# Squaring the keys in two halves, and moving one residual add from GpSimd to VectorE

**Trace summary.** How to read it: one execution, slowest core, us unless ns; L and a number is a source line. 1 busy time by engine, 2 the same in 40 slices (tenths; PEclk the granted TensorE clock), 3 DMA queues, 4 the chain that set the end, 5 groups by cost and what they waited for, 6 DMA issues and landing times.

```text
span 4026.0 us, 33769 instructions; the slowest of 8 cores (4007.0 to 4026.0 us)
## 1 busy us (share of the span) xinstructions
PE 2628.5 (65%) x11368; PEld 1145.1 (28%) x11368; DVE 1067.4 (27%) x1881; ACT 1095.2 (27%) x1714; POOL 224.0 (6%) x60
## 2 busy tenths in 40 slices
PE   0000019999787778988778888777847787425544
PEld 0000004444333333433333333333323333112221
DVE  0006201111033322233332233332223444302122
ACT  0003100000045333454433454533441222101111
POOL 0000000000000000000000000000001111103323
PEclk9999999999888888988888988888977777667777
DMA  9998780010200111100011110011033333442332
GB/s 130 132 171 287 211 152 37 37 41 38 67 18 11 27 27 27 27 23 14 18 27 27 27 26 15 13 27 27 6 113 102 111 109 115 116 91 85 95 84 94
DMA packets 351211, 282.25 MB, mean 70 GB/s; under 512 B 321090, under 2 KB 321090, under 8 KB 337474
## 3 DMA queue, kind: packets, MB, share of 16 engines
q1 hardware_dynamic: 273220, 204.59, 17.5%
q0 software_dynamic: 3072, 41.94, 7.7%
q10 hardware_dynamic: 74752, 33.57, 3.4%
HBM read 191.92 MB, written 117.44 MB: 77 GB/s over the span
## 4 chain that ended last, share of the span: by engine, by line
PE 51%; DVE 10%; ACT 9%; another core or an unknown queue 7%; ACTq 5%; POOL 5%; DMA 4%; issue 4%; SPq 4%; DVEq 0%; POOLq 0%
PE ps_b L362 11%; PE ps_v L264 11%; PE ps_b L380 6%; PE ps_b L523 6%; PE ps_b L528 6%; PE ps_b L481 5%; ACTq L803 4%; PE ps_c L702 3%; ACT P_sb L492 3%; DVE bn6b L638 2%; DVE t L410 2%; DMA xln_h<-xlnb 2%; SPq L220 2%; ACT kT L370 2%
## 5 line engine op out<-in xcount | busy, mean ns | idle before, releaser
L492 ACT ACTIVATE P_sb<-ps_b,negb 128x512 bf16<-128x512 f32 (+3 forms) x1280 | 686.5, 642 | 107.3 <-PE ps_b L481 105.1
L523 PE MATMUL ps_b<-P_sb,v_sb 128*128 128x512 bf16 (+3 forms) x1280 | 459.3, 360 | 64.5 <-DVE P_sb L500 50.8
L264 PE MATMUL ps_v<-wv_all,xT 128*128 128x512 bf16 x2048 | 444.5, 380 | 47.0 <-DMA wv_all<-wv_r 47.0
L362 PE MATMUL ps_b<-xT,wkh 128*128 128x512 bf16 x2048 | 447.1, 380 | 22.8 <-DMA wkh<-wk_bf 22.8
L528 PE MATMUL ps_b<-P_sb,ones_sq 128*128 128x512 bf16 (+3 forms) x1280 | 454.0, 359 | 0.0
L481 PE MATMUL ps_b<-qT,kT 128*128 128x512 bf16 (+3 forms) x1280 | 429.7, 364 | 6.6 <-DVE negb L456 6.6
L824 PE MATMUL ps_c<-big,qTj 128*128 128x512 bf16 x1024 | 239.8, 399 | 286.7 <-DMA qTj<-q_h 286.7
L236 PE MATMUL ps_v<-bv_sb,ones_f 1*128 1x512 f32 x8 | 7.2, 1072 | 541.0 <-DMA xT<-xln_h 541.0
L380 PE MATMUL ps_b<-xT,wqh 128*128 128x512 bf16 x1024 | 259.9, 421 | 81.0 <-ACT kT L370 81.0
L264 PEld LDWEIGHTS ps_v<-wv_all,xT 128*128 128x128 bf16 x2048 | 200.9, 98 | 291.7 <-issue 51.6
L362 PEld LDWEIGHTS ps_b<-xT,wkh 128*128 128x128 bf16 x2048 | 199.9, 98 | 263.1 <-issue 26.6
(11 more groups left out here) (75 smaller groups left out, 1682.4 us busy)
## 6 DMA issues: line engine op xcount, KB each, us to landing
xin<-x_seq SPq DMA_DIRECT2D x48, 1024.0 KB, 8.1
xln_h<-xlnb ACTq DMA_DIRECT2D x32, 512.0 KB, 8.5
v_nat<-vout SPq DMA_DIRECT2D x32, 512.0 KB, 2.6
v_sb<-v_nat SPq DMA_DIRECT2D x512, 32.0 KB, 1.9
x_h<-x1b SPq DMA_DIRECT2D x16, 1024.0 KB, 3.9
x1c<-x_h SPq DMA_DIRECT2D x16, 1024.0 KB, 7.5
out<-att SPq DMA_DIRECT2D x16, 1024.0 KB, 4.8
wq_bf<-wq_r POOLq DMA_DIRECT2D x1, 8192.0 KB, 88.0
```

What stands on the lines that cost most here:

```text
L264: tmm = P.do("tensor", lambda t, par=par, kc=kc, ncc=ncc, st=st: t.matmul(ps_v[:, par * 4 + ncc, :], xT[:, kc, st * 128:(st + 1) * 128], w ...
L362: tmm = P.do("tensor", lambda t, par=par, kc=kc, nc8=nc8: t.matmul(ps_b[:, nc8, :], wkh[:, par, kc, :], xT[:, kc, nc8 * 512:(nc8 + 1) * 51 ...
L492: t_e = P.do("scalar", lambda sc, i2=i2, qoff=qoff: sc.activation(P_sb[:, i2, qoff:512], ps_b[:, i2, qoff:512], AF.Exp, bias=negb[:, :], s ...
L523: P.do("tensor", lambda t, par=par, kt=kt, qcp=qcp, qoff=qoff, first=first, is_last=is_last, i2=i2: t.matmul(ps_b[:, 4 + qcp, qoff:512], v ...
```

**Old kernel.**

| what | value |
|---|---|
| two timed runs | 4027.1 and 4155.7 us (median 4091.4) |
| the profiled execution's own time | 4027.6 us |
| its span, slowest core | 4026.0 us |
| TensorE matmul busy | 2628.5 us (65%) |
| VectorE busy | 1067.4 us (27%) |
| ScalarE busy | 1095.2 us (27%) |
| GpSimd busy | 224.0 us (6%), 60 instructions |
| share of the chain that ended last | TensorE 51%, VectorE 10%, ScalarE 9%, GpSimd 5% |

**Reference program.**

```python
h = layernorm(x)                                  # x: 4 x 4096 x 2048, f32
q, k, v = h @ Wq + bq, h @ Wk + bk, h @ Wv + bv   # 16 heads of 128
y = softmax(causal(q @ k.T / sqrt(128))) @ v
x1 = x + layernorm(y @ Wo + bo)                   # the add that moves
h = layernorm(x1)
s = max(absmax(h, per row), 1e-7) / 127
a = clip(round(h / s), -128, 127)                 # int8
f = (a @ W8.T) * s * w_scale + bias               # cast to f16
out = x1 + layernorm(f)
```

**Change tried.** The square of kT becomes two instructions on halves of 2048 columns. The first half waits for the fourth of the eight copies of K, the second for the eighth; the first four sum matmuls wait for the first half only. Separately, the residual add of `c1_tail` goes to VectorE.

```diff
-                    t_sqk = P.do("vector", lambda v: v.tensor_tensor(
-                        sq_sb[:, :], kT[:, :], kT[:, :], ALU.mult),
-                        after=[t_kev] + ([t_attn_done[h - 1]] if h >= 1 else []),
-                        sem="vv")
+                    T2 = T // 2
+                    t_sqk_h = [None, None]
+                    for half in range(2):
+                        t_sqk_h[half] = P.do("vector", lambda v, half=half, T2=T2: v.tensor_tensor(
+                            sq_sb[:, half * T2:(half + 1) * T2],
+                            kT[:, half * T2:(half + 1) * T2],
+                            kT[:, half * T2:(half + 1) * T2], ALU.mult),
+                            after=[t_kev_half[half]] +
+                            ([t_attn_done[h - 1]] if h >= 1 else []),
+                            sem="vv")
+                    t_sqk = t_sqk_h[1]
...
-                        dep_m = [t_sqk, t_qmm]
+                        dep_m = [t_sqk_h[chunk // (T // 1024)], t_qmm]
...
-                t_x1[j] = P.do("gpsimd", lambda g, j=j, jp=jp: g.tensor_tensor(
+                t_x1[j] = P.do("vector", lambda v, j=j, jp=jp: v.tensor_tensor(
                     x1b[:, jp, :], wrk[:, :], xin2[:, jp, :], ALU.add),
-                    after=dep_x1 + [t_ln2], sem="gg")
+                    after=dep_x1 + [t_ln2], sem="vv")
```

More of the change, by code:

```diff
@@ L368, in build_nc @@
                     t_kev = None
+                    t_kev_half = [None, None]
                     for nc8 in range(n8):
@@ L373, in build_nc @@
                             after=[t_kmm, t_bqk], sem="ss")
+                        if nc8 == n8 // 2 - 1 or nc8 == n8 - 1:
+                            t_kev_half[0 if nc8 < n8 // 2 else 1] = t_kev
                     t_kproj_done[h] = t_kev
```

**After the run.** Run time went down by 0.58%.

| what | before | after |
|---|---|---|
| median of all timed runs | 4031.7 us (39 runs, 4024.4 to 4394.5) | 4011.8 us (40 runs, 4003.0 to 4361.8) |
| profiled execution: its own time, span of the slowest core | 4027.6, 4026.0 us | 4006.9, 4005.4 us |
| spans of the eight cores, mean | 4017.7 us | 3999.3 us |

The ratio of after to before is 0.9942, with a 95% interval from 0.9921 to 0.9963: 0.6% faster. In part of the executions of most kernels here the cores of one die, or of both, show a lower granted clock and the time grows by up to 9%, so the ratios leave those out, and a kernel with few other runs is read from its lowest times.

The account below looks back on a forecast made before the run. The prediction took a loop of one tail, one load and one tile's matmuls per two tiles as the bound. Zero for the heads and 8 x 2.3 = 18 us for the add took 4027 to 4009 us, range 3986 to 4031.

Parts of the forecast that it names:

- the case of no gain: Whole kernel: a denser output-projection stage lowers the granted clock, so the time stays at 4028 us or slightly longer; no separate chance.
- The split square: Heads: the square takes 2.29 us beside 16.25 us of query matmuls, so ending a microsecond sooner gains zero over 16 heads.
- The add's step: Tail, ScalarE copy to statistics of the sum: 5.22 us on GpSimd becomes about 2.6 on VectorE, saving about 2.3.
- The saving counts once in two tiles: Output projection: one tail, one load, one tile's matmuls per two tiles, so 8 x 2.3 = 18 us; in series 37.
- The way to the other side, a lower granted clock: Output projection: denser stage lowers the clock, matmuls slow by what tails save; 4028 us or slightly longer; no separate chance.

**Why the prediction was right.**

The kernel got 0.6% faster (ratio 0.9942, 0.9921 to 0.9963; median 4011.8 us), where 4009 us and 0.5% were forecast. The forecast's range, 3986 to 4031 us, also held the case of no gain, 4028 us; what tells the two apart is the ratio and the stage of the output projection, 18.9 us shorter on the mean of the cores where 18 us were forecast. The main cause is the residual add: with it on VectorE each of the 16 tails is about 2.2 us shorter, and every second saving is lost again because the next load of y is issued only behind the store that ends a tail. With the add moved alone the kernel took 4007.5 us (ratio 0.9954), and the stretch from the first store of quantized rows to the last, 15 tails, shrank from 418.2 to 401.8 us, as with the whole change.

**The split square counted zero: right.** The second half ends about a microsecond sooner after the copies of K, but the sum matmuls also wait for 16.3 us of query matmuls, and start behind them as before. From the first copy of K to the sum matmuls it is 21.27 us before and 21.30 after. With the split alone two runs took 4030.6 and 4031.5 us, within the 4024.3 to 4035.7 us of the kernel before beside them, and the 15 tails took 418.0 us. It costs VectorE a little time that nothing waits for: two halves of 1225 ns in place of one square of 2293 ns.

**The add's step from about 5.2 to 2.6 us, 2.3 us saved: right.** The step is the gap between the end of the ScalarE copy and the second statistics, with the add in it. It is now 2.63 us, of which the add is 2.29. Over 16 tails VectorE's idle time there of 118.3 us became 82.7 us with the add in it: 2.23 us a tail, so the mean step before was 4.86 us (2.63 + 2.23). The forecast started from 5.22 us, read from one tail whose add started 0.36 us late, and its 2.3 us left that out. The Trainium skill, "GPSIMD Engine Reference", section 3.1, "Elementwise — side-by-side cycle accounting", gives 4497 and 2293 ns for an add of 2048 f32 columns on GpSimd and VectorE; the traces here agree, with means of 4495 ns before and 2292 to 2293 ns after. What the tail saves is that difference: VectorE had nothing else to do while GpSimd added.

**The saving counts once in two tiles, 18 us and not 37: right, and this was the step that decided the size.** Of 35.6 us taken from the tails of one core, 17.4 came back as longer waits of VectorE for TensorE at the start of a tail. The matmuls of a tile wait for a load of y, the load stands in one queue behind the store that ends an earlier tail, and the tail of that tile waits for the matmuls. So the loop over two tiles is one tail, one load and one tile's matmuls. In the profile after, a load is issued at 3177.71, the bias and main matmuls run from 3183.28 to 3206.92, the tail from 3207.02 to the store at 3231.67: 54 us for two tiles. The other tail of the pair sits in the slack of this loop. When the loads were issued one tile earlier, in both kernels, the loop was gone: the tails ran back to back, and the move of the add was worth 33.6 us over 15 tails in place of 16.4, with lowest times of 4004.0 and 3964.5 us.

**The way to the other side, a lower granted clock: it did not come.** The forecast named this as its strongest rival: a denser stage, a lower clock, slower matmuls. Over the 15 tails of core 1 the granted clock of TensorE was 0.75 before and 0.77 after; it did not fall. Of the tiles behind the first two, every second one's bias matmuls followed a wait of TensorE of 1.2 to 4.3 us before and of at most 0.6 us after, on this core.

With the add moved and the loads early the tails alone set the length of the stage, at 24.2 us each.

**What to carry to other kernels.**

A faster step in a chain that two engines alternate on is worth its saving times the rounds of the loop that really closes, so find the loop before multiplying: follow one load back to the instruction that it was issued behind. An idle engine's second wait tells what came back; here VectorE's time on the add's step, waits included, shrank by 35.6 us and its wait for TensorE grew by 17.4, and the difference was the result. A load whose own inputs are long ready should not stand in a queue behind a store that waits for the end of a long tail.

**What the runs showed of the hardware that was not expected.**

The bias matmuls got faster though nothing in them changed. Their mean on the slowest core (core 1 before, core 5 after) fell from 1014 to 893 ns, 14.2 us in all; on core 1 alone it fell to 902 ns:

```profile
L694 PE MATMUL ps_c<-bo_sb,ones_f 1*128 1x512 f32 x128 | 107.7, 1014 | 130.3 <-DMA yTj<-yt_hb 117.4
```

```profile
L704 PE MATMUL ps_c<-bo_sb,ones_f 1*128 1x512 f32 x128 | 93.5, 893 | 124.1 <-DMA yTj<-yt_hb 113.5
```

The granted clock in two stretches of the profile after shows the difference. Each line gives the stretch, its length, busy time and count of PE, PEld, DVE, ACT and POOL, then PEclk, DMA share and GB/s:

```profile
3183.28:3190.40 7.12, 7.12 (x9) 2.50 (x10) 5.49 (x7) 0.68 (x2) 0.00 (x0) 0.50 0.61 250
...
3207.03:3212.00 4.97, 4.97 (x9) 1.71 (x10) 3.58 (x8) 0.42 (x2) 0.00 (x0) 0.72 0.41 171
```

The same eight matmuls ran at 0.50, the lower level of 1.2 GHz, after 10.87 us in which TensorE waited, and at 0.72, a mean over both levels of 1.2 and 2.4 GHz, when they followed the previous tile at once. In these two tiles this moved no end: the fast ones belong to the tile with slack, whose matmuls end some 3.6 us before its tail can start (3227.94 against 3231.51), and the tile on the loop keeps its 7.16 us.
